# Gated feed-forward: product and maximum in one instruction, on negated gate levels

## The edit

The gate units now get a maximum and a minimum each, and the two give the scale. Levels are rounded with the negated scale, so that they have the opposite sign, and the sigmoid is given the negated scale too. One instruction then multiplies levels and sigmoid levels and keeps the maximum of the product, which covers the negative gates. For positive gates the product grows with the gate, so the peak of the products is taken from the largest gate alone, by four instructions on one column. All sigmoid levels are VectorE's; five of the eight roundings of the input chunks go from VectorE to ScalarE, and the first up evacuation stands ahead of the wait for the scale.

```diff
 # ScalarE
-                def sig_levels(u):
-                    act.wait_ge(sig_r, u + 1)
-                    nc.scalar.activation(sq[u % 2][:, :], unit(u), ACT.Copy, scale=65536.0).then_inc(sqa_r, 1)
+                def whole(n):
+                    act.wait_ge(xlo_r, n - 1)
+                    nc.scalar.activation(lv[n % 2], chunk(xT, n), ACT.Copy, scale=inv[:, 0:1]).then_inc(lv_r, 1)
+                def peak_gate():
+                    nc.scalar.activation(peak_g[:, :], peak[:, 0:1], ACT.Copy, scale=sc[:, IG:IG + 1]).then_inc(peak_r, 1)
+                def peak_sigmoid():
+                    act.wait_ge(peak_r, 1)
+                    nc.scalar.activation(peak[:, 1:2], peak_g[:, :], ACT.Sigmoid, scale=sc[:, NG:NG + 1]).then_inc(peak_r, 1)
...
                     if k + 2 < NC:
                         high_x(k + 2)
-                act.wait_ge(sg_r, 2)
+                    if k + 3 < NC:
+                        whole(k + 3)
+                up_out(0)
+                act.wait_ge(sg_r, 3)
                 levels(0)
                 for u in range(NU):
-                    up_out(u)
+                    if u:
+                        up_out(u)
                     sigmoid(u)
-                    if u % 2:
-                        sig_levels(u)
+                    if u == 1:
+                        peak_gate()
+                    if u == 2:
+                        peak_sigmoid()
                     if u + 1 < NU:
                         levels(u + 1)
 # VectorE
-                def gate_max(u):
+                def gate_span(u):
                     dve.wait_ge(g_ev, u + 1)
-                    nc.vector.tensor_reduce(gmax[:, u:u + 1], unit(u), AX.X, ALU.max,
-                                            apply_absolute_value=True).then_inc(gm_s, 1)
+                    nc.vector.tensor_reduce(gmax[:, 0, u:u + 1], unit(u), AX.X, ALU.max)
+                    nc.vector.tensor_reduce(gmax[:, 1, u:u + 1], unit(u), AX.X, ALU.min).then_inc(gm_s, 1)
...
                 for k in range(NC):
-                    if k + 3 < NC:
-                        whole(k + 3)
                     if k + 2 < NC:
                         rest_x(k + 2)
                     for h in range(2):
-                        gate_max(2 * k + h)
+                        gate_span(2 * k + h)
...
                 def product(u):
-                    dve.wait_ge((sq_r, sqa_r)[u % 2], u // 2 + 1)
-                    nc.vector.tensor_tensor(unit(u), gq[u % 2][:, :], sq[u % 2][:, :], ALU.mult).then_inc(pr_r, 1)
-
-                def prod_max(u):
-                    dve.wait_ge(pr_r, u + 1)
-                    nc.vector.tensor_reduce(pmax[:, u:u + 1], unit(u), AX.X, ALU.max,
-                                            apply_absolute_value=True).then_inc(pm_s, 1)
+                    dve.wait_ge(sq_r, u + 1)
+                    nc.vector.tensor_tensor_reduce(unit(u), gq[u % 2][:, :], sq[u % 2][:, :], 1.0, 0.0, ALU.mult, ALU.max,
+                                                   pmax[:, u:u + 1]).then_inc(pr_r, 1)
...
                 for u in range(NU):
                     up_max(u)
-                    if u % 2 == 0:
-                        sig_levels(u)
-                    if u:
-                        prod_max(u - 1)
+                    sig_levels(u)
                     product(u)
-                prod_max(NU - 1)
+                    if u == 3:
+                        peak_levels()
+                    if u == 4:
+                        peak_product()
```

More of the change, by code:

```diff
@@ L1133, in gated_mlp @@
     with Scope(nc, "gm") as s:
[L1134 to L1137, removed]
+        gmax, umax, pmax = s.sb("gmax", [P, 2, NU]), s.sb("umax", [P, NU]), s.sb("pmax", [P, NU + 1])
+        red = s.sb("red", [P, 4])
+        allr = s.sb("allr", [P, 4])
+        sc = s.sb("sc", [P, 11])
+        peak = s.sb("peak", [P, 2])
+        peak_g, peak_s = s.sb("peak_g", [P, 1], I16), s.sb("peak_s", [P, 1], U16)
         SG, SU, SP, IU, IP, IG = range(6)
-        CG, CU = 8, 9
+        CG, CU, NG = 8, 9, 10
         wk, wv, wki, wvi = (x[:, t, :].bitcast(F32).rearrange("p (t n) -> p t n", t=2) for t in range(2) for x in xq)
@@ L1185, in gated_mlp @@
             u_st = [z.sem(f"u_st{h}") for h in range(2)]
-            sqa_r = z.sem("sqa_r")
+            span_r, peak_r = z.sem("span_r"), z.sem("peak_r")
             gq_r, sig_r, sq_r, pr_r = z.sem("gq_r"), z.sem("sig_r"), z.sem("sq_r"), z.sem("pr_r")
@@ L1247, in sigmoid @@
                     act.wait_ge(gq_r, u + 1)
-                    nc.scalar.activation(unit(u), gq[u % 2][:, :], ACT.Sigmoid, scale=sc[:, SG:SG + 1]).then_inc(sig_r, 1)
-                def sig_levels(u):
-                    act.wait_ge(sig_r, u + 1)
-                    nc.scalar.activation(sq[u % 2][:, :], unit(u), ACT.Copy, scale=65536.0).then_inc(sqa_r, 1)
+                    nc.scalar.activation(unit(u), gq[u % 2][:, :], ACT.Sigmoid, scale=sc[:, NG:NG + 1]).then_inc(sig_r, 1)
+                def whole(n):
[6 more added lines that the diff above has]
+                    nc.scalar.activation(peak[:, 1:2], peak_g[:, :], ACT.Sigmoid, scale=sc[:, NG:NG + 1]).then_inc(peak_r, 1)
                 high_x(0)
@@ L1299, in _ @@
                     for h in range(2):
-                        gate_max(2 * k + h)
+                        gate_span(2 * k + h)
                 dve.wait_ge(gm_s, NU)
-                nc.vector.tensor_reduce(red[:, 0:1], gmax[:, :], AX.X, ALU.max).then_inc(gred, 1)
+                nc.vector.tensor_reduce(red[:, 0:1], gmax[:, 0, :], AX.X, ALU.max)
+                nc.vector.tensor_reduce(red[:, 1:2], gmax[:, 1, :], AX.X, ALU.min).then_inc(span_r, 1)
+                dve.wait_ge(span_r, 1)
+                nc.vector.tensor_scalar(red[:, 1:2], red[:, 1:2], -1.0, None, ALU.mult).then_inc(gred, 1)
                 dve.wait_ge(gall, 1)
-                nc.vector.tensor_scalar(sc[:, SG:SG + 1], allr[:, 0:1], 1.0 / QACT, 1e-12, ALU.mult, ALU.max).then_inc(sg_r, 1)
+                nc.vector.tensor_tensor(allr[:, 1:2], allr[:, 0:1], allr[:, 1:2], ALU.max).then_inc(sg_r, 1)
                 dve.wait_ge(sg_r, 1)
-                nc.vector.reciprocal(sc[:, IG:IG + 1], sc[:, SG:SG + 1]).then_inc(sg_r, 1)
+                nc.vector.tensor_scalar(sc[:, NG:NG + 1], allr[:, 1:2], -1.0 / QACT, -1e-12, ALU.mult, ALU.min).then_inc(sg_r, 1)
+                nc.vector.tensor_scalar(sc[:, SG:SG + 1], allr[:, 1:2], 1.0 / QACT, 1e-12, ALU.mult, ALU.max)
+                nc.vector.tensor_scalar(peak[:, 0:1], allr[:, 0:1], 0.0, None, ALU.max)
+                dve.wait_ge(sg_r, 2)
+                nc.vector.reciprocal(sc[:, IG:IG + 1], sc[:, NG:NG + 1]).then_inc(sg_r, 1)
                 def up_max(u):
@@ new lines, in product, with peak_levels, peak_product @@
+                    nc.vector.tensor_tensor_reduce(unit(u), gq[u % 2][:, :], sq[u % 2][:, :], 1.0, 0.0, ALU.mult, ALU.max,
+                                                   pmax[:, u:u + 1]).then_inc(pr_r, 1)
+                def peak_levels():
+                    dve.wait_ge(peak_r, 2)
+                    nc.vector.tensor_scalar(peak_s[:, :], peak[:, 1:2], 65536.0, 65535.0, ALU.mult, ALU.min).then_inc(peak_r, 1)
+                def peak_product():
+                    dve.wait_ge(peak_r, 3)
+                    nc.vector.scalar_tensor_tensor(out=pmax[:, NU:NU + 1], in0=peak_g[:, :], scalar=-1.0, in1=peak_s[:, :],
+                                                   op0=ALU.mult, op1=ALU.mult).then_inc(pm_s, 1)
@@ L1326, in _ @@
                 for u in range(NU):
                     up_max(u)
-                    if u % 2 == 0:
-                        sig_levels(u)
-                    if u:
-                        prod_max(u - 1)
+                    sig_levels(u)
                     product(u)
-                prod_max(NU - 1)
-                dve.wait_ge(pm_s, NU)
+                    if u == 3:
+                        peak_levels()
+                    if u == 4:
+                        peak_product()
+                dve.wait_ge(pr_r, NU)
@@ L1335, in _ @@
+                dve.wait_ge(pm_s, 1)
                 dve.wait_ge(u_red, NU)
-                nc.vector.tensor_reduce(red[:, 1:2], umax[:, :], AX.X, ALU.max)
-                nc.vector.tensor_reduce(red[:, 2:3], pmax[:, :], AX.X, ALU.max).then_inc(gred, 1)
+                nc.vector.tensor_reduce(red[:, 2:3], umax[:, :], AX.X, ALU.max)
+                nc.vector.tensor_reduce(red[:, 3:4], pmax[:, :], AX.X, ALU.max).then_inc(gred, 1)
                 dve.wait_ge(gall, 2)
-                nc.vector.tensor_scalar(sc[:, SU:SU + 1], allr[:, 1:2], 1.0 / QACT, 1e-12, ALU.mult, ALU.max)
@@ L1341, in _ @@
-                nc.vector.tensor_scalar(sc[:, SP:SP + 1], allr[:, 2:3], sc[:, SG:SG + 1], 1.0 / (65536.0 * QACT),
+                nc.vector.tensor_scalar(sc[:, SU:SU + 1], allr[:, 2:3], 1.0 / QACT, 1e-12, ALU.mult, ALU.max)
```

(9 more changed lines are left out.)

## The program it belongs to

```python
def act_qdq(x):                       # qmax = 32767
    scale = jnp.maximum(jnp.max(jnp.abs(x)) / qmax, 1e-12)
    return jnp.clip(jnp.round(x / scale), -qmax - 1.0, qmax) * scale
def fixed_qdq_u16(x):                 # scale = 1 / 65536
    return jnp.clip(jnp.round(x / scale), 0.0, 65535.0) * scale
...
x = act_qdq(x)
up = act_qdq(x @ lpbq_dequant(w_up).T)
gate = act_qdq(x @ lpbq_dequant(w_gate).T)
sig = fixed_qdq_u16(jax.nn.sigmoid(gate))
gate = act_qdq(gate * sig)
o = act_qdq(gate * up)
return o @ lpbq_dequant(w_down).T
```

## Baseline

| | |
|---|---|
| time, median of 3 (lowest to highest) | 1501.83 us (1501.78 to 1501.98) |
| span of the profiled execution | 1499.1 us |
| busy in the span | TensorE 1272.8, VectorE 1052.8, ScalarE 821.5, GpSimd 523.5 us |
| gate part, first to last matmul's evacuation | 331 to 396.5 us of the span |
| up part, first gate levels to last product maximum | 399.3 to 491.8 us |
| next stage's first instruction on ScalarE | 493.8 us |

### Its profile

One profiled execution on the slowest core, in us unless ns is written; L12 is line 12 of the kernel. 1 busy time (PEld: TensorE's weight loads), 2 busy tenths in 40 slices (PEclk: granted clock), 3 DMA queues, 4 the chain that ended last, 5 costly groups with the idle time before them and its releaser, 6 DMA issues. The chain is left out here.

```text
span 1499.1 us, 29224 instructions
## 1 busy us (share of the span) xinstructions
PE 1272.8 (85%) x8841; PEld 970.2 (65%) x8842; DVE 1052.8 (70%) x2033; ACT 821.5 (55%) x1209; POOL 523.5 (35%) x429
## 2 busy tenths in 40 slices
PE   8789999959975748998899998651899999999996
PEld 4456766744432647865567667650789989899995
DVE  5769999785699784557688887775456565656653
ACT  4565655465699677426778776650344343434431
POOL 2066676500000000000767675476023333332333
PEclk9899999979998558959999999555899999999998
DMA  6100000000134753001132232465222222222220
GB/s 216 60 8 1 0 0 0 1 1 0 43 147 163 262 205 122 1 1 45 31 123 75 87 123 70 142 211 178 69 47 51 42 49 46 42 46 44 50 40 10
DMA packets 63789, 106.87 MB, mean 71 GB/s; under 512 B 9776, under 2 KB 50832, under 8 KB 63088
## 3 DMA queue, kind: packets, MB, share of 16 engines
q1 hardware_dynamic: 49424, 89.17, 18.0%
q0 software_dynamic: 14304, 16.93, 6.2%
HBM read 67.89 MB, written 40.01 MB: 72 GB/s over the span
## 5 line engine op out<-in xcount | busy, mean ns | idle before, releaser
L2120 POOL DMA_INDIRECT out<-ex_yo,ex_mt x78 | 134.2, 1721 | 317.3 <-DVE ex_yo L2095 181.1
L2039 ACT ACTIVATE ex_hT<-ex_ps_h,e_b1T,e_unscale 128x256 f32<-128x256 f32 x312 | 150.8, 564 | 115.2 <-PE ex_ps_h L1997 115.2
L1997 PE MATMUL ex_ps_h<-ex_xT_hi,a_arena 128*128 128x256 f16 x1248 | 212.5, 274 | 0.0
L704 PE MATMUL at_ps_y<-c_VW,at_pT_hi 128*128 (+1 forms) x1024 | 172.8, 274 | 1.3 <-DVE main_x_res L835 1.3
L682 PE MATMUL at_ps_s<-a_arena,at_xnT_hi 128*128 (+1 forms) x512 | 158.6, 393 | 15.9 <-issue 13.1
L1997 PE MATMUL ex_ps_h<-ex_xT_lo,a_arena 128*128 128x256 f16 x624 | 171.0, 274 | 0.0
L2010 PE MATMUL ex_ps_y<-a_arena,ex_hT_lo 128*128 x624 | 170.1, 273 | 0.0
L2010 PE MATMUL ex_ps_y<-e_w_lo,ex_hT_hi 128*128 x624 | 170.1, 273 | 0.0
L2010 PE MATMUL ex_ps_y<-a_arena,ex_hT_hi 128*128 x624 | 170.1, 273 | 0.0
L959 POOL TENSOR_TENSOR at_sc<-at_sc,at_ri 128x960 f32<-128x960 f32 (+1 forms) x96 | 131.9, 1389 | 86.0 <-DVE at_ri L830 85.6
L1201 PE MATMUL gm_bank<-f_xq,f_wide 128*128 (+1 forms) x576 | 128.3, 383 | 20.7 <-ACT gm_stg L1239 16.2
(11 more groups left out here) (323 smaller groups left out, 2805.3 us busy)
## 6 DMA issues: line engine op xcount, KB each, us to landing
at_half<-in_L_ffn_W SPq DMA_DIRECT2D x32, 512.0 KB, 3.9
up_scratch<-gm_stg SPq DMA_DIRECT2D x16, 768.0 KB, 3.2
gm_stg<-up_scratch SPq DMA_DIRECT2D x16, 768.0 KB, 4.4
ex_row<-xs SPq DMA_DIRECT2D x39, 260.0 KB, 2.7
rt_stage<-in_L_ffn_W SPq DMA_DIRECT2D x16, 512.0 KB, 4.8
main_x_res<-in_x SPq DMA_DIRECT2D x8, 512.0 KB, 12.0
out<-main_x_res SPq DMA_DIRECT2D x8, 512.0 KB, 4.1
xs<-rt_pad SPq DMA_DIRECT2D x18, 130.0 KB, 2.1
```

The source lines that it names most:

```text
L704: last = nc.tensor.matmul(ps_y[:, 0:D], a[j][:, n, :], b[:, bass.ds(off + n * D, D)], start=(n == 0 and i == 0), stop=(n == NP - 1 and i = ...
L1997: last = nc.tensor.matmul(ps_h[:, n, :], a[:, bass.ds(e * WN + d * HID + n * P, P)], b[:, d, :], start=(m == 0), stop=(m == 3 * DT - 1))
L2039: last = nc.scalar.activation(hT[:, n, :], ps_h[:, n, :], ACT.Relu, bias=b1T[:, bass.ds(e * HT + n, 1)], scale=unscale[:, 0, bass.ds(e, 1)])
L2120: nc.gpsimd.indirect_dma_start(out=acc[:, :], out_offset=bass.IndirectOffsetOnAxis(ap=mt[j][:, q, 1:2].bitcast(U32), axis=0), in_=yo[j][:, ...
```

## Forecast, written ahead of the run

VectorE bounds the up part at 5.5 us a unit, then ScalarE at 4.35: sixteen units save about 18 us, less 4 and 0.6, plus 1.4. The next stage's loads limit the gain to near 11.7: 1490 us, range 1486 to 1495.

## On the chip

New time over old: 0.9936, so faster.

The changed kernel takes 1491.11 us (median of 20 runs) against 1501.67 us for the kernel before (20 runs): ratio 0.9936, 95% interval 0.9909 to 0.9962, so 10.6 us faster. The interval is wide because in either kernel some executions took 15 to 20 us longer, which the medians hardly feel. The profiled execution is one of 1494.47 us, 3.4 above its median, with a span of 1492.7 us; times of stages are therefore compared inside the traces, from the last evacuation of the gate part.

A forecast was written before the change was run, and what follows sets the result against it.

The forecast's parts named there:

- The fused instruction costs what the product alone does: Up part, VectorE: if so, VectorE needs 4.4 us per unit, about 4.2 with overlap, against a turn of about 5.5.
- The way to the other side: Up part: fused instruction makes two passes (3.5 us), VectorE turns in 5.9 us, kernel about 1511 us; slower had chance 0.14.
- ScalarE then leads at 4.35 us a unit: Up part: ScalarE sets the pace at 4.35 us against 5.5 before; sixteen units save about 18 us.
- The second gate pass delays the scale by about 4.6 us, and the matmuls are not held: End of gate part: scale about 4 us later, plus 0.6; reductions about 7.4 us per chunk against TensorE's 7.8.
- the small operations (0.6): End of gate part: small operations add 0.6 us to the scale's delay of about 4 us.
- The first up evacuation, moved ahead of the scale, returned its 1.4 us: Start of up part: the first evacuation, moved ahead of the scale, gives back 1.4 us.
- The last up evacuation comes about 10 us earlier, the last product about 15: End of up part: last evacuation starts near 471 instead of 480.7, about 10 us earlier; last product ends about 15 earlier.
- The next stage's loads move by 10, not 15, so the gain is near 11.7: Next stage: loads issued only after the last evacuation, DMA busy until about 495; that end moves by 10, gain near 11.7.

## Review

### Why the prediction was right

The forecast was 1490 us; measured were 1491.11 us, 10.6 us less than before. The main cause: the fused multiply-and-maximum takes 1.76 us where product and maximum took 3.50, so that VectorE can make all sigmoid levels and still keep up with ScalarE; the loop then turns a unit in 4.35 us, where VectorE needed 5.42 before. With the product and the maximum apart again, and all else as changed, VectorE needed 5.86 us a unit and the kernel took 1511.45 us, 10.0 us slower than the kernel before.

Point by point:

- *The fused instruction costs what the product alone does.* Right: 1758 against 1751 ns, plus 82 ns to read the maximum out. The Trainium skill says in "VectorE: DVE Perf Modes", section "Two Vector instructions with no wait between them", that an instruction which also writes out its accumulator is two, the main one and an accumulator read; the trace agrees, with those 82 ns. The way to the other side, two passes of 3.5 us together and about 1511 us, did not come; the run with the two instructions apart, at 5.86 us a unit and 1511.45 us, shows that its price was sized well.
- *ScalarE then leads at 4.35 us a unit.* Right: 4.35 us between two sigmoids, with no idle time inside the loop. The fused instruction needs the moved sigmoid levels: put into the kernel before by itself, with ScalarE still making half of them, it gave 3.9 us (1498.05 against 1501.95, with an interval that reaches no change). All the rest of the change without it, the second gate pass included, cost 10.0 us; together they gain 10.6. The moved roundings of the input chunks were not tried by themselves.
- *The second gate pass delays the scale by about 4.6 us, and the matmuls are not held.* Right: the first gate levels start 4.74 us later, counted from the last gate evacuation, and matmuls kept their 7.77 us per chunk. With one pass per gate unit the scale was there 4.26 us earlier (4 were put down for the pass), and the 0.48 left against the kernel before are the small operations (0.6). All from the first levels to the joined maxima then came 3.8 us earlier. The kernel took 1488.5 us, though the intervals of the two overlap. The first up evacuation, moved ahead of the scale, returned its 1.4 us: from the first levels to the first sigmoid ScalarE needs 2.89 us, and 4.31 before.
- *The last up evacuation comes about 10 us earlier, the last product about 15.* Right: 9.4 and 14.5 us, in the profiled executions.
- *The next stage's loads move by 10, not 15, so the gain is near 11.7.* Right in kind, a little too high in size. This is the term that was mis-sized: 11.7 lets some of the 5 us between the two count, without a working for how much. The profile shows that none does. From the start of the last up evacuation to the first use of a loaded up product it is 14.63 us before and 14.72 us after. The kernel before had no wait there, but hardly any slack: its first load landed 0.9 us before the first use. In the changed kernel the load landed 14.7 us behind the evacuation instead of 13.7, which took up that slack; why is not shown, and in two other kernels that waited there, the one with the fused instruction alone and the one with one gate pass, it was 13.8 and 13.9 us. So what the product gained over the evacuation became a wait of 5.1 us for the load, and a second wait, for the load queued behind the value weights, grew from 4.3 to 5.8 us. With the weights' loads left out of both kernels, these waits of the changed one fell to nothing and 1.15 us, and the distance between the two grew from 10.6 to 15.0 us. The missing 4.4 us lie behind those loads. Part of that is that they are issued first and part that they keep the DMA engines busy (a share of 1.01 while ScalarE waits): without them the first load is issued 3.1 us sooner after the last evacuation, and lands 5.5 us after its issue instead of 9.6.

The nearness of 1490 and 1491.11 is in part luck. The interval of the measured gain reaches from 5.7 to 13.7 us, and what the profile pair shows at the end of the next stage, 8.75 us, is less than the 10.6 us of the medians, so 1.9 of these are not placed in any stage. The spans of the pair differ by 6.4 us, since this execution of the changed kernel had reached the end of its gate part 1.7 us later, before the up part began, and is 3.4 us above its kernel's median. Of the 1.7 us, 1.25 lie in the first chunk of the gate part, where TensorE's clock stood low for longer (see the last part). Why single executions differ by some microseconds was not tried.

### What to carry to other kernels

Fusing a reduction into the instruction that makes its input saved one pass over the data here, but it shortens the kernel only as far as another engine lets it: ask at once which engine leads then, and move work toward the one that was freed. An engine made faster at the end of a stage gains only up to the moment at which the next stage's loads land; a load that has no wait today may have hardly any slack either (0.9 us here), so compare its landing with its use, and do not look at its wait alone. A pass added to an engine that keeps up with the matmuls on average can still cost its backlog at the end of the stage, 4.26 us here.

### What the runs showed of the hardware

GpSimd's memsets, put in for the weights, lengthened one VectorE instruction and no other. The tensor-scalar operation that makes sigmoid levels took 2.64 us in the kernel before without the weights, beside four memsets of 7.04 us in sum, and 2.47 us in the changed one, beside 7.84 us of memsets, against 0.95 elsewhere; the reductions and products of 1.74 us beside the same memsets kept their time. VectorE's timeline in the kernel before without the weights:

```profile
478.27 1.74 DVE L1310 TENSOR_REDUCE gm_umax<-gm_stg 128x1 f32<-128x1536 f32 x1
479.94 2.64 DVE L1315 TENSOR_SCALAR gm_sq<-a_arena 128x1536 uint16<-128x1536 f32 x1
482.50 1.73 DVE L1323 TENSOR_REDUCE gm_pmax<-a_arena 128x1 f32<-128x1536 f32 x1
```

The Trainium skill says in "SBUF — State Buffer", section "Who interferes with whom", that VectorE in its modes with two ports and GpSimd exclude each other for a whole instruction, that `tensor_scalar` can enter such a mode, and that an instruction with one input outside of them is not held. The trace agrees, with 0.95 us become 2.64 and 1.74 unchanged.

The first chunk of the gate part took longer in some executions. TensorE had been idle for 4.55 us ahead of its first matmul, and the granted clock stood at 0.50 (1.2 GHz) for about 3 us from that matmul in the profiled execution of the kernel before and for about 6 in that of the changed one, then at 1.00 (2.4 GHz). ScalarE's wait for the first product was 5.61 and 6.86 us. The kernel before without the weights had 6.90, and the changed one with one gate pass 5.59, so both values come with the change and without it.

At the start of the up part the clock fell in the changed kernel and stayed at 1.00 in the one before. With the later scale TensorE stood idle for 4.92 us, until ScalarE had evacuated the second unit. The clock went to 0.50, and the 18 matmuls of the next unit took 7.00 us, against 4.05 for 18 at 1.00 in the kernel before (TensorE's timeline of the changed kernel, 398 to 420 us). They were done at 420.21, and ScalarE began to evacuate them at 420.71 with no idle time before, so this cost nothing here, by half a microsecond.

```profile
413.21 7.00 PE L1203 MATMUL gm_bank<-f_xq,f_wide 128*128 x18 [4.92 <-ACT gm_stg L1241]
```
